# Sparse attention: scores of a coming tile issued directly behind the masked scores on PE, and the turn of the outputs one step later

### Which function is being tuned?

```python
scores = jnp.einsum('bhqd,bhkd->bhqk', q, k) / jnp.asarray(np.sqrt(DK), (scores_dtype := q.dtype))
...
vals, idx = jax.lax.top_k(scores, kk)          # kk = 32
p = jax.nn.softmax(vals, axis=-1)
vg = jnp.take_along_axis(v[:, :, None, :, :], idx[..., None], axis=3)
ctx = jnp.einsum('bhqk,bhqkd->bhqd', p, vg)
```

### What does the change do?

On PE the scores of tile `s + 2` move from the end of step `s` to the place right behind the masked scores, ahead of count, values and the two turns. The turn of a head's outputs moves from 15 to 16 steps after its head's first tile, and DVE's use of the turned outputs (`invert`, `normalise`) from 17 to 18. No instruction is added or taken away, and ACT's and POOL's orders stay.

```diff
                 H, n = head_at(s, FIRST)
                 if H is not None:
                     mark(H, n)
+                if s + 2 < NT:
+                    scores(s + 2)
                 if 0 <= s - 6 < NT:
                     count(s - 6)
                 H, n = head_at(s, FIRST + 2)
...
                 H, n = head_at(s, 6)
                 if H is not None and n == 0:
                     turn_peak(H)
-                H, n = head_at(s, 15)
+                H, n = head_at(s, 16)
                 if H is not None and n == 0:
                     turn_out(H)
-                if s + 2 < NT:
-                    scores(s + 2)
...
             for s in range(END):
                 if s < NT:
                     dve.wait_ge(copied, s + 1)
-                H, n = head_at(s, 17)
+                H, n = head_at(s, 18)
```

### What does the profiler show before the change?

The page is one execution under the profiler, slowest core; times in us unless marked ns, Lnnn a source line. Parts: engine busy times, 40 slices in busy tenths (PEclk is TensorE's granted clock), DMA queues, the critical chain, the costliest instruction groups (busy, mean ns, idle before and its releaser), DMA issues. The chain is left out here.

```text
span 3005.1 us, 67654 instructions
## 1 busy us (share of the span) xinstructions
PE 2601.7 (87%) x18713; PEld 1627.6 (54%) x18713; DVE 2507.2 (83%) x18065; ACT 1839.2 (61%) x2372; POOL 1744.3 (58%) x3813
## 2 busy tenths in 40 slices
PE   7948999999999999999999999972645999999998
PEld 5513444444444444444444444432545999999998
DVE  6869999999999999999999999945645777776774
ACT  2228888888888888888888888850211222222222
POOL 2028888888888888888888888840260112111212
PEclk9969999999999999999999999985767999999999
DMA  6851112112112112112121121103332222232221
GB/s 202 255 156 37 28 37 63 28 37 64 28 39 62 28 43 57 28 47 54 28 50 50 28 53 47 28 1 65 118 105 97 69 71 70 57 73 56 57 45 18
DMA packets 110059, 186.10 MB, mean 62 GB/s; under 512 B 30064, under 2 KB 72304, under 8 KB 106608
## 3 DMA queue, kind: packets, MB, share of 16 engines
q1 hardware_dynamic: 90224, 150.28, 18.6%
q0 software_dynamic: 17920, 29.52, 4.7%
q10 hardware_dynamic: 1536, 1.99, 0.2%
HBM read 122.16 MB, written 61.64 MB: 61 GB/s over the span
## 5 line engine op out<-in xcount | busy, mean ns | idle before, releaser
L665 DVE MAX8 a_cand<-a_sc 128x8 f32<-128x43 f32 (+1 forms) x12288 | 1570.5, 194 | 84.5 <-ACT a_sc L604 84.4
L604 ACT COPY a_sc<-a_ps_s 128x1024 f32<-128x1024 f32 x512 | 520.7, 1017 | 167.8 <-PE a_ps_s L504 164.4
L615 ACT ACTIVATE a_pT<-a_ps_e 128x1024 f32<-128x1024 f32 x512 | 521.3, 1018 | 89.2 <-PE a_ps_e L525 86.1
L1606 POOL DMA_INDIRECT out<-e_y,e_xin x80 | 123.8, 1547 | 609.3 <-ACT e_y L1731 564.7
L521 PE MATMUL a_ps_e<-a_floor,a_onesb 128*128 128x384 bf16 x1024 | 335.6, 328 | 161.6 <-ACT a_pT L615 159.8
L597 ACT ACTIVATE a_side<-a_sc,a_next_under 128x1024 bf16<-128x1024 f32 x384 | 445.1, 1159 | 2.4 <-POOL a_next_under L762 2.4
L523 PE MATMUL a_ps_e<-a_big,a_side 128*128 128x128 bf16 x4096 | 394.4, 218 | 0.0
L523 PEld LDWEIGHTS a_ps_e<-a_big,a_side 128*128 128x128 bf16 x4096 | 313.3, 97 | 149.2 <-issue 0.6
L525 PE MATMUL a_ps_e<-a_qs,a_ks 99*128 99x512 bf16 x1024 | 390.8, 382 | 0.0
L1663 PE MATMUL e_ps_gu<-e_xh,e_wl 128*128 128x256 f32 x1280 | 361.9, 283 | 5.0 <-DVE e_xl L1742 5.0
L749 POOL TENSOR_SCALAR a_side<-a_sc,a_top 128x1024 bf16<-128x1024 f32 x128 | 364.8, 2850 | 0.0
(11 more groups left out here) (228 smaller groups left out, 5059.4 us busy)
## 6 DMA issues: line engine op xcount, KB each, us to landing
a_mask<-in_mask SPq DMA_DIRECT2D x32, 512.0 KB, 6.1
a_ks<-scr_k SPq DMA_DIRECT2D x32, 384.0 KB, 4.6
a_qs<-scr_q SPq DMA_DIRECT2D x192, 64.0 KB, 5.3
scr_disp<-a_blank SPq DMA_DIRECT2D x16, 650.0 KB, 7.3
e_xin<-scr_disp SPq DMA_DIRECT2D x40, 260.0 KB, 2.8
a_vs<-scr_v SPq DMA_DIRECT2D x32, 272.0 KB, 5.3
p_ctxT<-in_ctxT POOLq DMA_DIRECT2D x8, 1024.0 KB, 9.2
a_ks<-scr_k SPq DMA_DIRECT2D x32, 256.0 KB, 5.4
```

What stands on the lines that cost most here:

```text
L604: nc.scalar.copy(sc[:, T % SCORES, :], ps_s[:]).then_inc(copied, 1)
L615: nc.scalar.activation(pT[:, 2 * n:2 * n + 2, :].rearrange("p k q -> p (k q)"), ps_e[:], ACT.Exp).then_inc(expd, 1)
L665: ins = nc.vector.max(c[:, 8 + n:8 + n + 7 * CH + 1:CH], sc[:, T % SCORES, pl.cut[n]:pl.cut[n + 1]])
```

### How fast was the old version?

| what | value |
|---|---|
| time, median of 3 runs | 3003.98 us (3003.71 to 3006.16) |
| profiled execution: its time, and the span in the trace | 3006.82 us, 3005.1 us |
| first and last start of a score matmul (the attention) | 196.7 us, 1977.9 us |
| busy over the span: PE, DVE, ACT, POOL | 87%, 83%, 61%, 58% |
| 1000 to 1400 us, of 400: PE, DVE, ACT, POOL | 364.24, 384.57, 352.29, 338.16 us |
| one copy of scores, one exponential, one `side` by ACT | 1017, 1018, 1159 ns |

### What was predicted before the run?

The prediction took DVE's own work, 384.57 us per 400 us of the attention, as the bound once its waits for ACT's copy (84.4 us) shrank. About four fifths back gave 3004 - 66 = 2938 us, range 2920 to 2972 us.

### What happened to the run time?

New time over old: 0.9844, so faster.

The changed kernel takes 2958.07 us (median of 4 runs, 2956.52 to 2958.70) against 3004.36 us of the kernel before beside it: ratio 0.9844, 95% interval 0.9827 to 0.9861, so 46 us faster. The forecast was 2938 us with 2920 to 2972 us around it: the direction and the range held, the gain was 46 us and not 66. The span of the profiled execution is 2955.8 us.

What follows compares the result with a forecast made beforehand.

Steps and rivals of the forecast that it cites:

- The main cause: Attention: scores moved earlier run while ACT is still at the exponential, so ACT's copy, for which DVE waits 84.4 us, finds them ready.
- DVE sets the pace in the attention: Attention before the change: DVE, busy 384.57 of 400 us, was taken as the engine that sets the pace.
- loop of two engines holding each other up: Attention: ACT's copy waits 164.4 us for PE's scores, and PE's masked scores wait 159.8 us for ACT's exponential.
- What remains is DVE's own work: Attention after the change: only DVE's own work, 384.57 per 400 us, was claimed to remain.
- about four fifths of DVE's idle time: Attention: expected gain of some 66 us out of the 84.4 us that DVE waits for ACT's copy.
- The ceiling: Attention: the most that could come back was put at DVE's 84.4 us of waits for ACT's copy.
- the prediction's floor of 2920 us: Whole kernel: the lowest time claimed possible, 2920 us, if all 84.4 us of DVE's waits came back.
- The feared way to slower: PE, blocked at scores, delays count, values, masked scores and exponential: 0.38 us in each of 128 heads, about 3053 us; slower 0.07.

### Why was the prediction right in direction and a third too high in gain?

**The main cause, and it was forecast.** Before the change PE issued the scores of a coming tile last in its step, behind the count, the values and the turn of the outputs. ACT's copies waited 164.4 us for them and DVE 84.4 us for the copies. With the scores behind the masked scores, PE computes them while ACT is still at work for earlier tiles (writing the keys to leave out, or taking the exponential); the copies' wait fell to 34.4 us, nearly all of it at the start, DVE's to 23.1 us, one wait at the first tile, and the time from 3004.36 to 2958.07 us. Moving the scores alone gave 2963.43 us, so their place is the main part; moving the turn alone gave 2980.99 us, and there DVE's longest wait for a copy in the steady state fell from 0.6 to 0.2 us: it too takes load from the step in which DVE waited longest.

**"DVE sets the pace in the attention" was wrong for the kernel before.** It was read from 384.57 busy us of 400, the largest of all engines. But with 53 us of searches added to DVE, the kernel before took 3005.73 us against 3005.11: DVE had the room. With POOL's long instruction halved it took 3002.81 against 3004.40, so it was not POOL either. What is left is the loop of PE and ACT, in which the copy waited for the scores (164.4 us) and the masked scores for the exponential (159.8 us); changing the order of PE's instructions alone made the kernel faster. The prediction named this loop of two engines holding each other up, and its gain rests on it.

The Trainium skill, Perfetto Trace Analysis, section Identifying the Most-Contended Engine, takes the engine with the highest occupancy as the most contended and as the one to optimize first. These runs do not agree with it: before the change DVE had the highest occupancy, 96%, and more work on it cost 0.6 us.

**"What remains is DVE's own work" is the step that failed.** The prediction took the gain as about four fifths of DVE's idle time, 66 us, and looked for the rest in the filling of the pipeline and in steps where ACT has an extra copy. But after the first tile DVE no longer waits for a copy at all. What stopped the gain at 46 us is POOL. Before the change POOL waited 48.3 us for DVE between 220 and 1920 us of the span; after it POOL waits for no other engine there, and others wait for POOL: DVE 14.8 us (0.7 before), ACT 37.0 us (0.9 before). From the first to the last of its long instructions, one for each head, POOL took 1772.4 us before and 1729.0 us after, with 1528.7 us of instructions between them both times. So 43 of the 46 us are waits that POOL had, and it has no more to give.

The run that shows it: with POOL's long instruction halved in the changed kernel (2850 to 1495 ns; it writes the keys to leave out for a quarter of the tiles, and this kernel leaves out finding the 32 best for those) the time is 2924.71 us, 33 us less than the changed kernel, while the same relief in the kernel before gives 1.6 us, within the interval. And 53 us of added DVE work in the changed kernel cost only 20 us, so some 33 us of it went into time that DVE had spent waiting. The two runs meet: 2978.50 us with the search less 53 us is 2925 us, and that is what the lighter POOL gave. 2925 us is the time at which DVE's own work sets the end; there DVE was busy for 400.00 of 400 us and POOL waited 153 us for it.

**Why POOL looked as if it had room.** It read 338 of 400 us before and 347 after, 87%. The missing 13% is not room: it lies in short gaps between POOL's own instructions. The groups of POOL's instructions in the changed kernel, 220 to 1920 us (busy, mean ns, idle before):

```profile
L770 POOL TENSOR_SCALAR a_gone_two<-a_cand,a_top 128x48 f32<-128x48 f32 x500 | 234.5, 469 | 34.7
L782 POOL TENSOR_TENSOR a_left<-a_cand,a_gone 128x80 f32<-128x80 f32 x499 | 176.5, 354 | 41.6
L773 POOL TENSOR_TENSOR a_cand<-a_cand,a_gone_two 128x48 f32<-128x48 f32 x499 | 142.1, 285 | 41.6
L762 POOL TENSOR_SCALAR a_next_under<-a_top,a_gap 128x1 f32<-128x1 f32 x374 | 117.7, 315 | 40.2
L759 POOL TENSOR_SCALAR a_gap<-a_top 128x1 f32<-128x1 f32 x374 | 71.2, 190 | 33.4
```

No releaser stands behind these idle times: 41.6 us in 499 times is 0.083 us each. Three of the groups (L773, L782, L762) wait by semaphore for POOL's own instruction just before them, and start 0.083 to 0.107 us after its end. The other two (L770, L759) wait for DVE's results; why they too start 0.07 and 0.09 us late when DVE has long been done is not shown. The gaps are no hidden waits for another engine: in the kernel before, where POOL had room, they are as long (40.6 us in 487 times for L782). These five groups make 191 us of 1700, 45 of every 400 us, and the small groups left out here bring the sum to about the 53 that POOL's busy time lacks. With them a head takes POOL 13.38 us from long instruction to long instruction, and 14.34 us in the one head of four that also looks for odd rows; 127 heads make 127 x 13.38 + 31 x 0.96 = 1729 us, and the first and last of these instructions stand 1729.0 us apart.

The Trainium skill, GPSIMD Engine Reference, section 2.1 Instruction dispatch, says that successive POOL instructions are no barrier between POOL's cores, so that an instruction that reads what another core wrote in the one before needs a wait on that one's semaphore. In this trace the three groups that have such a wait start 0.083 to 0.107 us behind the instruction that they wait for.

**The ceiling was off twice, in opposite ways.** The prediction used DVE's 84.4 us of waits as the most that could come back. 22.9 us of that was the wait for the first tile, which stayed (23.1 us). On the other side the trace shows too little of DVE's idle time: the lighter POOL brought the changed kernel 80 us under the kernel before, more than the 61 us of waits left without the first tile. DVE's records overlap: in the timeline successive searches start 0.10 us apart but last 0.2 us each, so a wait shorter than the overlap leaves no gap between them. That such short waits make up the difference of some 18 us is worked out, not shown on their own. The added searches point the same way: with them the change of PE's order was worth 27 us (3005.73 to 2978.50), where the trace shows 12.1 us of waits of DVE. That the prediction's floor of 2920 us lies near the 2925 us of the lighter POOL is therefore luck.

**The feared way to slower did not come.** It was that PE, blocked at the scores until ACT's copy is done, holds up the masked scores behind. PE is now blocked there about once a head: between 220 and 1920 us the weight load in front of the scores waits for the copy 125 times, 39.8 us in all (2.5 us before). But nearly all of that passes while PE still multiplies the masked scores; the score matmuls themselves show 2.1 us of idle time in a single wait, and the masked scores waited 118.8 us for the exponential, against 152.4 us before.

**Left open.** Moving the scores alone gave 2963.4 us, 5 us more than with the turn moved as well, though POOL waits for no other engine in either. The traces show where these 5 us lie: POOL's 3772 instructions from the first to the last long one sum up to 1535.9 us with the scores moved alone and to 1528.7 us with both parts, each larger group some 1 to 3 ns longer in the mean, and the stretch takes 1734.8 against 1729.0 us. POOL's instructions are as long (1535.6 us) with the turn moved alone, and in the kernel before with the added search, so it is not the place of the scores that lengthens them; what does is open. Without it, as an estimate, the place of the scores alone would give the whole gain.

### What carries over to other kernels?

Before counting an engine's idle share as room, see whether it waits for another engine: an engine that never does, with only short gaps between its own instructions, sets the pace at 87% busy as firmly as another does at 100%. When a change frees one engine, the gain ends where the next one's waits for others run out, so read for every engine how long it waits for others and take the smallest as an estimate of the ceiling, rather than the waits of the busiest engine alone. Here POOL's 48 us were the smallest and the gain was 46 us. It is no strict bound: with the lighter POOL the smallest were DVE's 60 us, and the gain was 78 us (3002.81 to 2924.71), as short waits of DVE do not show. And in a loop of two engines over single buffers, issue first what the other engine's next instruction needs, before work that nobody waits for.

### What did the runs show that was not expected?

- 53 us of added work on an engine that was busy 96% of the time cost 0.6 us, and 173 us less work on another one gave nothing in the kernel before; both changed the result only after the order on PE had been changed.
- Two changes to PE's order that are worth 42 and 24 us alone are worth 46 us together: the gain ends where POOL's waits do.
- POOL's instruction over 1024 columns took 2850 ns and over 512 columns 1495 ns (with a fixed bound instead of one from memory). If the bound makes no difference, that is an estimate of 2.65 ns for each column and some 140 ns beside.
- POOL's instructions come in two lengths, 0.5% apart, in kernels with the same work on POOL: 1528.7 or 1528.8 us in sum in three of them, 1535.6 to 1535.9 us in three others. What makes the difference is open.
